# Value tiles without zero blocks: one 33-column product per head instead of four accumulated 132-column products

## What was changed

v is kept as 8 heads of 33 columns, without the zeros. `own` does one matmul for each head, which starts and stops its own 33 columns of the bank, in place of four that are added up over 132 columns. The update of the state reads the same 132 values as before, now side by side. ScalarE writes v in that form, and the memset that made the zeros is gone.

```diff
-            v1 = [mix(f"v1{g}", [P, G, KT, HPK, HPK, E1]) for g in range(2)]
+            v1 = [mix(f"v1{g}", [P, G, NH, E1]) for g in range(2)]
...
-        def own_blocks(v):
-
-            whole = v[:, :, :, :, :, :]
-            return bass.AP(whole.tensor, whole.offset, [whole.ap[0], [HPK * HPK * E1, G * KT], [(HPK + 1) * E1, HPK], [1, E1]])
-
...
                 def own(k):
-                    for r in range(HPK):
-                        last = T.matmul(o[:, k * HPK * E1:(k + 1) * HPK * E1], decay[st.g][:, b * NH + k * HPK + r, 0:L],
-                                        v1[st.g][:, b, k, r, :, :].rearrange("p q e -> p (q e)"), start=r == 0, stop=r == HPK - 1)
+                    for h in range(k * HPK, (k + 1) * HPK):
+                        last = T.matmul(o[:, h * E1:(h + 1) * E1], decay[st.g][:, b * NH + h, 0:L], v1[st.g][:, b, h, :], start=True, stop=True)
                     return last
...
                     last = T.matmul(u[:, k * HPK * E1:(k + 1) * HPK * E1], k_tm[:, b, k * P:(k + 1) * P],
-                                    own_blocks(v1[st.g])[:, b * KT + k], start=True, stop=True)
+                                    v1[st.g][:, b, k * HPK:(k + 1) * HPK, :].rearrange("p h e -> p (h e)"), start=True, stop=True)
...
-                V.memset(v1[g][:, :, :, :, :, :].rearrange("p b k r q e -> p (b k r q e)"), 0.0)
...
-                last = V.memset(own_blocks(v1[g])[:, :, :, DH:E1], 1.0)
+                last = V.memset(v1[g][:, :, :, DH:E1].rearrange("p b h o -> p (b h) o"), 1.0)
...
-                    A.activation(own_blocks(v1[st.g])[:, KT * b:KT * (b + 1), :, 0:DH], OX[b % 2][:, 0:INNER].rearrange("p (k r e) -> p k r e", k=KT, r=HPK), ACT.Copy).then_inc(v_kept, 1)
+                    A.activation(v1[st.g][:, b, :, 0:DH], OX[b % 2][:, 0:INNER].rearrange("p (h e) -> p h e", h=NH), ACT.Copy).then_inc(v_kept, 1)
```

## What the kernel has to compute

```python
Smat = jnp.einsum('bhcid,bhcjd->bhcij', qc, kc) * qk_scale * Dmat
num = jnp.einsum('bhcld,bhcde->bhcle', qbar, Cs) + jnp.einsum('bhcij,bhcje->bhcie', Smat, vc)
den_l = jnp.einsum('bhcld,bhcd->bhcl', qbar, ns) + Smat.sum(-1)
den = jnp.maximum(jnp.abs(den_l), jnp.exp(-m_comb)) + eps
h = num / den[..., None]
...
C_new = dec[..., None, None] * C + jnp.einsum('bhld,bhle->bhde', kbar, vv)
```

## Baseline

| what | before |
|---|---|
| time, median of 3 runs | 1922.59 us (1922.53 to 1924.9) |
| the profiled execution's own time; its span | 1915.7 us; 1913.6 us |
| PE busy, matmul records | 1503.6 us (79%), 10371 |
| DVE busy | 1293.8 us (68%) |
| ACT busy | 841.2 us (44%) |
| POOL busy | 946.5 us (49%) |
| granted TensorE clock, mean over the span | 0.904 |

### Its profile

The page is one execution under the profiler, slowest core; times in us unless marked ns, Lnnn a source line. Parts: engine busy times, 40 slices in busy tenths (PEclk is TensorE's granted clock), DMA queues, the critical chain, the costliest instruction groups (busy, mean ns, idle before and its releaser), DMA issues. The chain is left out here.

```text
span 1913.6 us, 34207 instructions
## 1 busy us (share of the span) xinstructions
PE 1503.6 (79%) x10371; PEld 1194.4 (62%) x10371; DVE 1293.8 (68%) x4076; ACT 841.2 (44%) x2062; POOL 946.5 (49%) x945
## 2 busy tenths in 40 slices
PE   2499889899889998888999998898299998884000
PEld 1377677777678777776777767776267776563000
DVE  4278888888888888888888888886633334453222
ACT  1354555445554555545554455542045554442000
POOL 1323455455554655446554555545500007776776
PEclk8689999999999999999999999998599999997555
DMA  3523233322333223332233323341234346665333
GB/s 90 167 84 123 82 101 118 127 98 96 102 113 133 91 99 115 103 128 92 97 120 117 108 96 103 113 133 45 83 118 134 132 147 194 206 200 158 96 106 89
DMA packets 128077, 222.65 MB, mean 116 GB/s; under 512 B 20895, under 2 KB 84677, under 8 KB 123845
## 3 DMA queue, kind: packets, MB, share of 16 engines
q1 hardware_dynamic: 85509, 123.93, 18.8%
q0 software_dynamic: 30912, 76.07, 14.1%
q10 hardware_dynamic: 11520, 20.98, 2.9%
HBM read 160.29 MB, written 60.61 MB: 115 GB/s over the span
## 5 line engine op out<-in xcount | busy, mean ns | idle before, releaser
L1639 POOL DMA_INDIRECT expert_rows<-slot_out,slot_idx x256 | 245.0, 957 | 277.2 <-issue 276.0
L1584 POOL TENSOR_SCALAR_AFFINE_SELECT decay<-decay 128x2048 f32<-128x2048 f32 x64 | 126.8, 2001 | 430.0 <-DMA decay<-stab_dram 430.0
L1596 POOL DMA_INDIRECT slot_in<-xn,slot_i x256 | 273.1, 1067 | 100.1 <-issue 74.1
L1423 ACT ACTIVATE decay<-decay,cols 128x128 f32<-128x128 f32 x1024 | 311.2, 388 | 17.4 <-POOL decay L1584 17.4
L722 PE MATMUL bank<-v,decay 128*128 128x132 f32 x2048 | 291.1, 291 | 15.5 <-DVE decay L986 15.5
L722 PEld LDWEIGHTS bank<-v,decay 128*128 128x128 f32 x2048 | 264.7, 201 | 21.2 <-DVE decay L986 18.9
L986 DVE TENSOR_TENSOR decay<-bank,decay 128x512 f32<-128x512 f32 x256 | 164.6, 684 | 42.2 <-ACT decay L1423 22.8
L860 PE MATMUL bank<-tile_xT,w_now 128*128 128x512 f32 x320 | 163.4, 636 | 24.5 <-DVE tile_xT L1276 23.9
L670 PE MATMUL bank<-wvg,xm 128*128 128x272 f32 x512 | 135.8, 410 | 37.8 <-DVE gates L950 25.6
L868 PE MATMUL bank<-w_now,hidden 128*128 128x128 f32 x1280 | 156.6, 276 | 0.0
L1559 POOL DMA_INDIRECT x_rows<-table_x,x_idx x132 | 126.1, 955 | 56.7 <-issue 55.0
(11 more groups left out here) (186 smaller groups left out, 2739.1 us busy)
## 6 DMA issues: line engine op xcount, KB each, us to landing
decay<-stab_dram SPq DMA_DIRECT2D x32, 2048.0 KB, 7.1
tile_rows<-slot_in SPq DMA_DIRECT2D x80, 256.0 KB, 2.7
slot_out<-tile_out ACTq DMA_DIRECT2D x80, 256.0 KB
h<-h_sb SPq DMA_DIRECT2D x32, 256.0 KB, 2.9
h_again<-h SPq DMA_DIRECT2D x32, 256.0 KB, 3.1
out<-out_rows SPq DMA_DIRECT2D x32, 256.0 KB, 2.8
slot_in<-xn,slot_i POOLq DMA_INDIRECT x256, 2.2
expert_rows<-slot_out,slot_idx POOLq DMA_INDIRECT x256
```

The lines of the kernel that those rows point to most:

```text
L1423: last = A.activation(e, e, ACT.Exp, bias=cols[st.g][:, 0, b * NH + h:b * NH + h + 1])
L1584: Q.affine_select(out=m, in_=m, compare_op=ALU.is_ge, fill=MASKED, base=0, pattern=[[0, GH // 2], [1, L]], channel_multiplier=-1).then_inc ...
L1596: Q.indirect_dma_start(out=slot_in[:, :], out_offset=bass.IndirectOffsetOnAxis(ap=slot_i[st.g][:, j:j + 1], axis=0), in_=xn[st.g][:, j % G ...
L1639: Q.indirect_dma_start(out=expert_rows[st.g][:, j, :], out_offset=None, in_=slot_out[0:rows, :], in_offset=bass.IndirectOffsetOnAxis(ap=sl ...
```

## A guess before measuring

The prediction took TensorE as the bound in attend of each mixer step; 15 us of saved record time less 7 us for the clock gave 8 us saved, 1914 us, range 1896 to 1955.

## Measured

New time over old: 1.1666, so slower.

| what | before | after |
|---|---|---|
| time, median | 1923.74 us (1922.53 to 1930.45, 4 runs) | 2246.68 us (2244.31 to 2249.16, 4 runs) |
| the profiled execution's span | 1913.6 us | 2243.0 us |
| PE busy | 1503.6 us (79%) | 1904.4 us (85%) |
| granted TensorE clock, mean | 0.904 | 0.717 |

The ratio is 1.1666, with a 95% interval of 1.1642 to 1.1691: 17% slower, some 323 us.

What follows compares the result with a forecast made beforehand.

Steps and rivals of the forecast that it cites:

- What a narrow record costs: Attend's products with v: weights set the pace, 33 columns save 11 ns of 112 a record, 22 us in 32 steps.
- How much of the saved record time arrives: In and behind attend, waits for VectorE's weighted scores and logits let two thirds of 22 us arrive, 15 us.
- The zeroing at the start gives nothing: Two memsets of v at the start, 3.58 us each, end long before the first gathered rows arrive; no gain.
- The clock: Thinner attend and the sparse stretch behind: an additional fall before q and k projections in some five steps, 7 us lost.
- the prediction's strongest way to the slower side: Each step has another 4 us at the lower clock: 2 us lost, 64 us in 32 steps, less 15, about 1970 us.

## Review

### Why the prediction was wrong

The main cause of the 323 us is the granted clock. With a quarter of the columns in each product with v and as many weights to load as before, TensorE streams little in attend (the part of a mixer step with these products), and it then runs nearly all of attend, and the start of the projection of q behind it, at 1.2 GHz in place of 2.4. This is shown, not argued: with every part of the change kept and only the streamed width put back from 33 to 132 columns, the kernel took 1927.3 us, the same as before (ratio 1.0007, 0.9987 to 1.0028); and with the narrow products kept and columns added to the state's update, it took 1987.4 us, 259 us less than the changed kernel for more work.

**What a narrow record costs: the size was wrong, unseen in the result.** The prediction held that the weights set the pace, which is right, and took that pace from the mean of the router's eight 8-column records, 101 ns in place of 112, which made 22 us for all products with v. In three of the steps of the kernel after the clock is still high when attend begins and for some 5 us more. There eight 33-column records do take 0.81 us, 101 ns each in the mean. But in the trace their starts are 111 or 112 ns apart, as with 132 columns; only the second starts early, 31 ns behind the first. The first 132-column record behind the run then takes 196 ns in place of 112, so that the four of the product with the state take 0.54 us in place of 0.45. Of the 0.10 us that eight narrow records save, 0.09 is given back by the next product. So the 22 us were not there to be saved. The timeline of PE and, below it, the windows of that step of the kernel after (in a window's row the third value from the end is the granted clock):

```profile
944.51 0.98 PE L717 MATMUL bank<-v,decay 128*128 128x33 f32 x8
945.32 0.70 PE L730 MATMUL bank<-state,qT 128*128 128x132 f32 x4
945.86 0.61 PE L738 MATMUL bank<-v,k_tm 128*128 128x132 f32 x4
947.46 1.97 PE L717 MATMUL bank<-v,decay 128*128 128x33 f32 x16 [0.99 <-DVE decay L980]
```

```profile
944.00:946.00 2.00, 1.96 (x22) 1.75 (x19) 1.76 (x5) 2.00 (x8) 0.00 (x0) 1.00 0.00 0
946.00:948.00 2.00, 1.01 (x10) 0.82 (x8) 1.49 (x4) 0.68 (x3) 0.00 (x0) 1.00 0.00 0
948.00:950.00 2.00, 2.00 (x18) 2.00 (x18) 2.00 (x5) 1.04 (x4) 0.00 (x0) 0.95 0.03 8
950.00:952.00 2.00, 2.00 (x11) 2.00 (x11) 1.89 (x8) 0.15 (x1) 0.00 (x0) 0.50 0.51 131
```

The scores were done and the clock was still at 1.00 when attend began; it fell near 949.8 us, inside attend. So the thin stretch, with its wait of 0.99 us, does both: it fails to bring the clock back where it has fallen in the scores (20 of the 32 falls) or within 0.6 us of attend's first product with v (9), and in the 3 other steps it lets it fall some 5 us later. Why a fall comes in the scores or right behind them in 29 steps now and in 16 before, though the change does not touch the scores, was not tried.

**How much of the saved record time arrives: wrong, unseen in the result.** The prediction counted two thirds of 22 us, 15 us, because it took TensorE for the bound of attend, whose records follow each other without a gap. At the higher clock hardly anything arrives. With 66 columns a product, an attend at the higher clock took 14.97 us against 15.05 with 132 columns, since the saving is mostly given back and TensorE waits for VectorE's weighted scores and columns in both (0.99 and 0.98 us, against 0.98 and 0.83). The attend without a gap from which the prediction read was one behind a low clock, in which TensorE has to catch up; with the clock high, VectorE paces it. Products of 99 columns gave nothing measurable either (ratio 1.0003, 0.9983 to 1.0023).

**The zeroing at the start gives nothing: right.** The two 3.58 us memsets went, and the first transposes of x started at 53.5 us, 53.2 before.

**The clock: the right mechanism with the wrong extent, and this is the step that failed.** The prediction wrote that attend and the stretch behind it become as thin as the scores, behind which the clock falls, and then booked only "an additional fall in a few of the steps, before the projections of q and k", 7 us in all. The reasoning should have gone on: before the change the clock fell in 16 of the 32 steps, in the scores or within 0.2 us of attend's start, and each time it came back in attend, whose dense products follow there. With the thin ones it fell in each of the 32 steps and never came back in attend, but 31 times only in the 512-column projection of q and once behind the last attend; the time at the lower clock went from 82 to 982 us. The runs showed attend at 23.7 us in place of 15.1 in the mean, and the projection of q at 5.4 in place of 3.4: 10.6 us a step, where the prediction's strongest way to the slower side had 2, 1970 us in all, and even that lay outside its stated range, which ended at 1955. The price of the lower clock stood in the trace before: at the lower clock eight records of the product took 1.76 us (220 ns each), where it took 112 ns each at the higher. In the kernel after 16 narrow ones take 3.27 us there (204 ns). With 64 records that is 92 ns x 64 = 5.9 us a step; the 32 other 132-column records, which go from some 113 to 255 and 220 ns, add 16 x 142 + 16 x 107 ns = 4.0 us. These 9.9 us, less the part of before that was at the lower clock already and less the waits that vanish, are attend's 8.6.

The Trainium skill, TensorE: Matmul & The Clock Gate, What's actually happening, says that "the default state is throttled, and activity releases the throttle", and names two levels. The traces agree: the records of the clock show 0.50 and 1.00 in the 2 us windows that hold no change. In HAM oscillation — how this bites in real kernels, it ties the repeated falls to waits that leave the engine idle. Here the measurement decides, and it shows that no long wait is needed: in the 6 us ahead of 25 of the 32 falls in the kernel after TensorE never waited longer than 0.32 us, and PE is busy for 2.00 of 2.00 us in that kernel's windows at the lower clock.

### What to carry to other kernels

Zero blocks that widen a product can pay for themselves: on a product whose pace is set by its weight load the extra columns cost next to nothing (the starts of the records are some 112 ns apart with 132, 66 and 33 columns), while they keep TensorE streaming and its clock high. Before cutting the width of a product, look at where the clock falls and what brings it back; if the product to be thinned is what brings it back, price the whole stretch up to the next dense one at half the clock. A "busy" PE says nothing on this: look at the granted clock of the stretch, and at what a record costs from start to start.

### What the runs showed of the hardware that was not expected

- The dependence on width is a cliff, not a slope: 132, 99, 66 and 33 columns a product gave 1927, 1927, 1944 and 2247 us. The time at the lower clock from the first scores to the end of the last attend was 96, 120, 198 and 982 us, and 82 us before the change.
- Added work can make a kernel faster: 231 more columns in each of the update's products took 259 us off the changed kernel.
- In a run of f32 records with 128x128 weights each, the starts are 111 or 112 ns apart at the higher clock with 33 columns, as with 132; at the lower one they are 213 or 214 ns apart with 33 columns and 220 with 132. So at the lower clock a product that streams little suffers nearly in full.
- A mean over a short run misleads. The second of the narrow records starts 31 ns behind the first (72 ns at the lower clock), and the first 132-column record behind the run takes 196 ns in place of 112 (360 in place of 220): this is why the product with the state shows 255 ns a record at the lower clock (1050.81 to 1051.83 us for four) and the update's behind it 220 ns.
- With the update widened, two steps spent 20.5 and 27.3 us of attend at the lower clock and the others at most 6.1, at the same instructions; what decides between them was not tried.
